# Wide attention: scores in two pairs of banks with one exponential for each pair, and two slots instead of three

### What is the reference?

```python
def _L1_attn_ref(v, WQ, WK, WV, Wout, bout):
    B, S, C = v.shape
    H = HEADS                                  # 8, C = 64, S = 2048, B = 2
    q = (v @ WQ).reshape(B, S, H, C)
    k = (v @ WK).reshape(B, S, H, C)
    val = (v @ WV).reshape(B, S, H, C)
    scores = jnp.einsum('bshc,bthc->bsth', q, k) * SCALE
    A = jax.nn.softmax(scores, axis=2)
    u = jnp.einsum('bsth,bthc->bshc', A, val).reshape(B, S, H * C)
    return u @ Wout + bout
```

### Which lines change?

The scores get four banks, as two pairs. A score of even number waits until the exponential of the pair two before it is done; ScalarE takes one exponential of 1024 columns over both banks of a pair, after the pair's second score. The buffers of probabilities become four of 1024 columns in place of eight of 512. The slots for preps and pieces go from three banks to two (banks 4 and 5), and with `SLOTS` their waits: a prep or piece now waits until the slot used two before it is free.

```diff
--- before.py
+++ after.py
@@ -1148,7 +1148,7 @@
     return prepare
 
 
-SLOTS = 3
+SLOTS = 2
 JW = D + 2
 LEAD = 12
 GROUP = 4
@@ -1256,7 +1256,7 @@
     nc = m.nc
     groups = P // W
     items, turned, joined_at = plan(heads, lead)
-    S0, X0, O_BANK, M_BANK = 0, SLOTS, 6, 7
+    S0, X0, O_BANK, M_BANK = 0, 4, 6, 7
     TILES = CHUNKS * QT
     AHEAD = len(probs)
     row0 = D
@@ -1305,19 +1305,19 @@
                 if i.kind == "score":
                     if i.at == 0:
                         pe.wait_ge(small_read, turned[i.u] + 1)
-                    if i.n >= SLOTS:
-                        pe.wait_ge(exp_done, i.n - SLOTS + 1)
-                    ops.score(i, m.bank(S0 + i.n % SLOTS)).then_inc(score_ready, 1)
+                    if i.n % 2 == 0 and i.n >= 4:
+                        pe.wait_ge(exp_done, i.n // 2 - 1)
+                    ops.score(i, m.bank(S0 + i.n % 4)).then_inc(score_ready, 1)
                 if i.kind == "values":
                     tile = i.u * TILES + i.x * GROUP
-                    pe.wait_ge(exp_done, tile + GROUP)
+                    pe.wait_ge(exp_done, (tile + GROUP) // 2)
                     if i.x == 0 and i.u:
                         pe.wait_ge(outT_done, i.u)
                     for r in range(GROUP):
                         g = r % groups
                         last = nc.tensor.matmul(m.bank(O_BANK)[g * W:(g + 1) * W, :],
                                                 ops.values_of(i.g, i.x * GROUP + r),
-                                                probs[(tile + r) % AHEAD], start=i.x == 0 and r < groups,
+                                                probs[(tile + r) // 2 % AHEAD][:, r % 2 * BANK:(r % 2 + 1) * BANK], start=i.x == 0 and r < groups,
                                                 stop=i.last and r >= GROUP - groups, skip_group_check=True)
                     if i.last:
                         last.then_inc(out_ready, 1)
@@ -1335,9 +1335,10 @@
                 if i.kind == "prep":
                     act.wait_ge(slot_ready, i.n + 1)
                     ops.act_prep(i, m.bank(X0 + i.n % SLOTS))
-                if i.kind == "score":
+                if i.kind == "score" and i.n % 2:
                     act.wait_ge(score_ready, i.n + 1)
-                    nc.scalar.activation(probs[i.n % AHEAD], m.bank(S0 + i.n % SLOTS), ACT.Exp).then_inc(exp_done, 1)
+                    nc.scalar.activation(probs[i.n // 2 % AHEAD], m.psum[:, (S0 + i.n % 4 - 1) * BANK:(S0 + i.n % 4 + 1) * BANK],
+                                         ACT.Exp).then_inc(exp_done, 1)
                 if i.kind == "out":
                     act.wait_ge(out_ready, i.u + 1)
                     nc.scalar.activation(outT[i.u % 2][:], m.bank(O_BANK), ACT.Copy).then_inc(outT_done, 1)
@@ -1978,7 +1979,7 @@
             C = m.sbuf("wide_C", [P, 8 * JW], F32, c)
             split_channels(m, X, XS)
             wide_constants(m, a, X, XS, KB, A_hi, A_lo, C)
-            probs = [m.sbuf(f"wide_probs{k}", [P, BANK], F32, c)[:] for k in range(8)]
+            probs = [m.sbuf(f"wide_probs{k}", [P, 2 * BANK], F32, c)[:] for k in range(4)]
             attend(m, "wide", B * 8, D, LEAD, wide_operands(X, XS, KB, A_hi, A_lo, C), probs, m.H)
 
         normalize(m, m.H, X, LN_EPS)
```

### What does the profiler show before the change?

The page is one execution under the profiler, slowest core; times in us unless marked ns, Lnnn a source line. Parts: engine busy times, 40 slices in busy tenths (PEclk is TensorE's granted clock), DMA queues, the critical chain, the costliest instruction groups (busy, mean ns, idle before and its releaser), DMA issues. The chain is left out here.

```text
span 4565.8 us, 47680 instructions
## 1 busy us (share of the span) xinstructions
PE 3775.3 (83%) x15808; PEld 2374.9 (52%) x15808; DVE 2524.2 (55%) x5190; ACT 1570.4 (34%) x2499; POOL 304.8 (7%) x276
## 2 busy tenths in 40 slices
PE   5488787797797678788884887799999999999678
PEld 4354454454454444444444887455555555555378
DVE  3656646647647443544434555666666666666544
ACT  0232332332333313222231222344444444444423
POOL 0201101101101000100000000000000000000000
PEclk9697786787787756666665776799999999999855
DMA  0100000000000000000000000000000000000000
GB/s 21 56 3 3 5 3 3 5 3 3 5 3 0 1 26 6 5 3 3 3 2 17 0 0 0 8 1 1 1 1 1 1 1 1 1 1 1 1 10 9
DMA packets 16727, 24.64 MB, mean 5 GB/s; under 512 B 9562, under 2 KB 12827, under 8 KB 15941
## 3 DMA queue, kind: packets, MB, share of 16 engines
q1 hardware_dynamic: 16581, 22.91, 1.6%
HBM read 17.66 MB, written 1.05 MB: 4 GB/s over the span
## 5 line engine op out<-in xcount | busy, mean ns | idle before, releaser
L1358 DVE TENSOR_REDUCE wide_part<-psum 128x1 f32<-128x512 f32 x1024 | 699.6, 690 | 519.2 <-PE psum L1486 515.0
L1340 ACT ACTIVATE wide_probs<-psum 128x512 f32<-128x512 f32 x1024 | 604.6, 600 | 736.8 <-PE psum L1491 694.4
L1318 PE MATMUL psum<-wide_probs,X 128*64 128x512 f32 x2048 | 495.9, 605 | 0.7 <-ACT wide_probs L1340 0.7
L1486 PE MATMUL psum<-XS,wide_QH 128*128 128x512 f32 x1024 | 433.6, 437 | 25.4 <-ACT wide_QH L1478 22.6
L1490 PE MATMUL psum<-wide_QH,XS 128*128 128x512 f32 x1024 | 408.3, 399 | 0.0
L1491 PE MATMUL psum<-wide_QL,KB 128*128 128x512 f32 x1024 | 404.5, 395 | 0.0
L531 DVE TENSOR_REDUCE relative_part<-psum 128x1 f32<-128x512 f32 x512 | 343.9, 689 | 48.0 <-PE psum L879 19.5
L1486 PEld LDWEIGHTS psum<-XS,wide_QH 128*128 128x128 f32 x1024 | 189.7, 190 | 285.0 <-issue 249.3
L501 ACT ACTIVATE X<-psum 128x1024 f32<-128x1024 f32 x128 | 131.0, 1023 | 448.8 <-PE psum L870 366.0
L501 ACT ACTIVATE causal_probs<-psum 128x1024 f32<-128x1024 f32 x160 | 160.9, 1021 | 358.3 <-PE psum L1130 185.1
L531 DVE TENSOR_REDUCE causal_part<-psum 128x1 f32<-128x512 f32 (+2 forms) x320 | 192.8, 611 | 158.9 <-PE psum L1119 89.2
(11 more groups left out here) (284 smaller groups left out, 6582.8 us busy)
## 6 DMA issues: line engine op xcount, KB each, us to landing
turn<-turns_dram SPq DMA_DIRECT2D x1, 4096.0 KB, 12.1
ids<-tokens_dram SPq DMA_DIRECT2D x1, 2048.0 KB
relative_values<-Vall SPq DMA_DIRECT2D x8, 256.0 KB, 2.7
rope<-rope_table_dram SPq DMA_DIRECT2D x1, 2048.0 KB, 7.8
causal_values<-Vall SPq DMA_DIRECT2D x8, 256.0 KB, 2.3
wsplit_full<-gated_up_dram SPq DMA_DIRECT2D x2, 724.0 KB, 7.2
tables_pe<-pe_table_dram SPq DMA_DIRECT2D x1, 1024.0 KB, 4.9
relative_w<-rel_rows_dram SPq DMA_DIRECT2D x16, 64.0 KB, 2.1
```

What stands on the lines that cost most here:

```text
L1318: last = nc.tensor.matmul(m.bank(O_BANK)[g * W:(g + 1) * W, :], ops.values_of(i.g, i.x * GROUP + r), probs[(tile + r) % AHEAD], start=i.x ...
L1340: nc.scalar.activation(probs[i.n % AHEAD], m.bank(S0 + i.n % SLOTS), ACT.Exp).then_inc(exp_done, 1)
L1358: nc.vector.tensor_reduce(part[i.c % 2][:, i.x * CHUNKS + i.y:i.x * CHUNKS + i.y + 1], m.bank(X0 + i.n % SLOTS), axis=AX.X, op=ALU.max).th ...
L1486: return nc.tensor.matmul(bank, QH[i.g % 2][:, q:q + P], XS[:, first:first + BANK], start=True, stop=True)
```

### What were the times without the change?

| | before |
|---|---|
| median of 3 runs | 4546.28 us (4537.31 to 4549.7) |
| profiled execution: its own time, its span | 4567.53 us, 4565.8 us |
| busy over the span: PE, DVE, ACT | 83%, 55%, 34% |
| wide attention, stretch 2914 to 4290 us: PE, DVE, ACT busy | 1354.5, 825.1, 647.2 us of 1376 us |
| the same stretch: PE idle put down to the copy of the projected queries (L1478) | 21.1 us in 62 waits |
| exponential of 512 columns there (L1340), count, mean | 1018, 600 ns |
| maximum of a piece (L1358), count, mean | 995, 690 ns |

### What happened to the run time?

Slower: a run takes 3.2% more time than it did.

| | before | after |
|---|---|---|
| median of the timed runs | 4547.99 us (4 runs) | 4692.07 us (4 runs) |
| ratio, 95% interval | | 1.0315 [1.0285, 1.0344] |
| wide attention, from the first to the last start of a values matmul (L1318) in the profiled run | 2914.1 to 4292.8: 1378.7 us | 2881.3 to 4402.6: 1521.3 us |

The kernel became 144 us slower. The stage that was changed grew by 142.6 us, so it holds the whole difference. (The two profiled spans, 4565.8 and 4675.5 us, lie only 110 us apart: the unchanged stages ahead of this one ended 33 us earlier in the profiled run of after, with a granted clock of 0.74 against 0.72 over the first 2900 us. So the stage itself is compared here.)

The account below looks back on a forecast made before the run. TensorE, busy 1354.5 of 1376 us, was taken to bound the wide attention. To the 4547.99 us before, 134 us for late second pieces and 45 us for clock falls were added: 4725 us predicted, range 4650 to 4795.

Parts of the forecast that it names:

- The path: Wide attention, around each projection of queries: the copy moves about 0.5 us later, the second piece starts near 3030.0, not 3027.8.
- The rival: At each projection, VectorE reaches the low part earlier, hiding the second piece's wait: about 4530 us; faster 0.05, same 0.04.
- The size per chunk: Wide attention, scores and values queued behind the second piece: about 2.1 us lost per chunk, 64 x 2.1 = 134 us.
- The term for the clock: TensorE's lulls behind projections: a clock fall costs about 1.7 us, in somewhat under half of the chunks 45 us more.
- two slots keep pace elsewhere: Pieces away from the projections: two slots just keep pace, as the second-last reduction ends when its bank is wanted.
- The wider exponential bought nothing: ScalarE in wide attention: shorter exponentials buy little by themselves; two of 512 columns take 1.29 us, one of 1024 1.02.

### Why was the prediction right, and where its terms were off?

The measured time is 4692 us against 4548 before, 1.0315 [1.0285, 1.0344]; 4725 us in a range of 4650 to 4795 was forecast. **The main cause is the third slot that was given up:** with two slots alone, and the exponentials left as they were, the kernel took 1.0309 [1.0265, 1.0354] of the time of before, and 131.7 of the 142.6 us that the changed stage lost. The second maxima piece behind each projection of queries has to wait until the projection's own bank is free, and that waits for the copy on ScalarE, then for the first piece and its reduction, and only then for the low part, the subtraction on VectorE that frees it. Moving the low part ahead of that reduction, with two slots still, took the ratio down to 1.0112 [1.0071, 1.0152].

**The path was right.** The prediction followed the order around one projection: the pair's exponential delays the copy by about 0.5 us (0.43 us measured, as the wait for it went from 0.34 to 0.76 us), and the second piece, the scores and the values behind it move by some 2.1 us. From the first score behind the projection to the values it is 4.14 us, 2.07 before: 2.07 us. The rival, that VectorE would reach the low part early enough to hide the wait, fell: the second piece waited 1.37 us for it behind each of 62 projections.

**The size per chunk was a little high.** It counted 64 x 2.1 = 134 us. From one chunk to the next it is 23.70 us without a fall, 21.74 before: 1.96 us. Two of the 64 projections lie ahead of the first values, so the stage lost 62 x 1.96 = 122 us. The missing 0.1 us of a chunk comes back where a chunk ends: with pairs, ScalarE's copy of the output no longer stands behind single exponentials, and the small matmuls follow the score before them at 0.23 us instead of 0.28, and the next piece follows at 0.81 instead of 0.88.

**The term for the clock was mis-sized.** It said that a fall costs 1.7 us and follows somewhat under half of the lulls, 45 us. Measured: 12 falls behind 62 projections, 20 us in all. Ten cost some 1.4 us each (7.45 against 6.06 us from the second piece to the second group of values behind it), and two that lasted about twice as long cost 2.9 us each. A short one costs less than half of 3.5 us because part of it lies where TensorE waits anyway: with a mean clock of 0.61 over 3178 to 3180 us, that fall began near 3178.4, and the piece started at 3178.79. So 122 + 20 = 142 us, and the stage grew by 142.6 us; the forecast's 179 was too much by 12 for the chunks and 25 for the falls. Why 12 lulls were followed by a fall and 50 were not stays open.

**That two slots keep pace elsewhere was right.** Between the first and the last values no wait of a piece for another piece's reduction shows (2.5 us in all lie ahead of that), and when the low part was moved, no wait appeared in its place.

**The wider exponential bought nothing, as was said, and cost a little.** ScalarE's exponentials fell from 604.6 to 524.7 us of busy time, but ScalarE had idle time to spare, and TensorE, busy 1354.5 of 1376 us, set the time. Its price is the late copy: with the copy also put ahead of the pair's exponential the kernel was 27.6 us shorter in this stage than with the low part first alone. Compared directly, two slots alone take 1510.4 us in the stage and two slots with pairs 1521.3 us. The pairs cost 0.33 us more in a chunk (20 us), but had 12 falls (20 us) instead of 19 (30 us).

**The step that missed in the experiments:** for two slots alone I had expected 1.022 with "some" falls. The lull there is shorter than with pairs, yet 19 of them were followed by a fall. The length of a lull alone doesn't tell how many fall.

A remainder of 18 us over before is left even with both reorderings (1.0039 [1.0017, 1.0061]); the trace puts it on the second piece, which starts 0.63 us behind the first, where it was about 0.3 us. The pairs with three slots were not tried: four banks of scores, three slots, the output and the small matmuls are nine banks, and this layout has eight.

### What carries over to other kernels?

A ring of buffers isn't sized by its mean rate but by its slowest user: here two slots carried the stream of pieces, each freed by one reduction of 0.69 us, without loss, and failed only at the one projection in 17 users whose bank is freed by a chain over two other engines. Before giving up a buffer, follow the longest chain from fill to free and count how many later users come before its end, in the order of the engine that fills. If the buffer has to go, put the step that frees it first on its engine: one moved line gave back about two thirds of the loss.

### What did the runs show of the hardware?

Behind each projection TensorE has a lull, while it waits for the projection's bank. Lulls that look alike don't all bring the clock down. In the changed kernel 12 of 62 were followed by a fall. Six of the falls, from 3178 to 4015 us, lay 167 us apart, behind every seventh chunk, but at 3032 and 3059 us, and again at 4158 and 4185 us, two chunks next to each other had one. With two slots alone they came every 72 us but for one longer gap, behind every third chunk, though the lull was shorter (3.70 against 4.14 us from the score to the values). With the low part put ahead of the first piece's reduction, 2.91 us for the same stretch, none came. In the changed kernel the clock was 1.00 over 3176 to 3178 us, 0.61 and 0.53 over the next two stretches of 2 us, which hold the changes between the levels, then 1.00 again; over 3032 to 3038 us it was 0.50. The Trainium skill, "TensorE: Matmul & The Clock Gate", Part 1, names two states of the clock gate, 1.2 and 2.4 GHz; the rows agree, as means between 0.50 and 1.00. The Trainium skill says there, too, that the activity monitor's window runs freely and isn't reset by the kernel. That lulls alike end differently would fit this, but no run here shows it by itself.

An exponential from PSUM over 1024 columns, across two banks, took 1026 ns, two of 512 columns 2 x 600 ns: (1026 - 600) / 512 = 0.83 ns a column and about 0.17 us for each instruction. The Trainium skill, "ScalarE: Activation LUTs", What ACT_TABLE_LOAD costs, gives 186 ns and 0.833 ns for each element for an activation with immediate scale and bias. This exponential is called without a bias operand, and the trace agrees: the slope is the same, and both durations lie within 15 ns of what that gives.
